# Attention stage: order of head means, squares, variances, query turns and x statistics

## The edit

Both head means (keys and queries) stand at the end of a unit, ahead of the spreading of the maxima; before, the second stood at the start of the next unit. Squares and variances stand in steps 0 and 1, not 1 and 2, 2 and 3, and the squares ahead of the exponentials. In groups 1 to 3 the queries are turned at step 9, not 11, and the two banks of the projections are taken in the other order. The sums are inverted after step 2, not 6, and the inverse is saved at step 14 in groups 0 to 2. The statistics of x are issued in two pieces, each at a step of its own. On GpSimd the bias of y is added between centring and head norm instead of last, and the small power for x stands between the two rotations.

```diff
--- before.py
+++ after.py
@@ -30,14 +30,14 @@
 QS_DONE = tuple(min(max(4 * (i - 1) // 3, 0), T * HG) for i in range(16))
 PROJECT_DONE = (4, 8, 9, 10, 12, 14, 15, 16, 16, 16, 16, 16, 16, 16, 16, 16)
 WEIGH_AT = (5, 7, 10, 13)
-TURN_AT, SAVE_AFTER = ((8, 11), (8, 10)), ((0, 1, 4, 7), (0, 1, 4, 7))
+TURN_AT, SAVE_AFTER = ((8, 11), (8, 9)), ((0, 1, 4, 7), (0, 1, 4, 7))
 OUT_DONE, ADD_AFTER = (0, 0, 1, 3, 4, 6, 8, 10, 12, 14, 16, 16, 16, 16, 16, 16), (4, 6, 8, 10)
 Z_AT, Z_HIGH_AT, Z_LOW_AFTER = (12, 12, 13, 13), (13, 13, 14, 14), (13, 13, 14, 14)
 MAX_AT, SAVE_MAX_AT = 14, 14
-X_NORM_AT, STATS_AFTER, FINAL_AFTER, SHIFT_AFTER = (6, 7, 8, 9), (5, 7), 9, 4
-VAR_AFTER, SQUARE_AT = (2, 3), (1, 2)
-TURN_HIGH_AT, TURN_LOW_AFTER = ((9, 12), (9, 11)), ((10, 13), (10, 12))
-INVERT_AFTER, INVERSE_AT, INVERSE_SAVE_AT, ATTN_HIGH_AT, ATTN_LOW_AFTER = 6, 11, 12, 0, 0
+X_NORM_AT, STATS_AFTER, FINAL_AFTER, SHIFT_AFTER = (6, 7, 8, 9), (3, 5, 6, 8), 9, 4
+VAR_AFTER, SQUARE_AT = (0, 1), (0, 1)
+TURN_HIGH_AT, TURN_LOW_AFTER = ((9, 12), (9, 10)), ((10, 13), (10, 11))
+INVERT_AFTER, INVERSE_AT, INVERSE_SAVE_AT, ATTN_HIGH_AT, ATTN_LOW_AFTER = 2, 11, (14, 14, 14, 12), 0, 0
 NB = 3
 SIDES = (1, 0)
 
@@ -386,16 +386,18 @@
                 if left >= 2:
                     for s in range(2):
                         centre(U + 2, s)
+                if g >= 2:
+                    for t in range(2 * (g - 2), 2 * (g - 1)):
+                        add_bias(b, t)
+                if left >= 2:
                     for s in range(2):
                         head_norm(U + 2, s)
+                if left >= 3:
+                    rotate(U + 3, 0)
                 if g == 3 and more:
                     x_rstd(b + 2)
                 if left >= 3:
-                    for s in range(2):
-                        rotate(U + 3, s)
-                if g >= 2:
-                    for t in range(2 * (g - 2), 2 * (g - 1)):
-                        add_bias(b, t)
+                    rotate(U + 3, 1)
 
             x_rstd(0)
             pool.wait_ge(load, 16 * len(loads))
@@ -434,11 +436,14 @@
             last.then_inc(split_done, 1)
             dve.wait_ge(split_done, 1)
 
-            def x_stats(b, t):
+            def x_variance(b, t):
 
                 if t == 0:
                     dve.wait_ge(x_in, 16 * (b + 1))
                 nc.vector.bn_stats(stats[:, t, :], z[:, t, :])
+
+            def x_stats(b, t):
+
                 nc.vector.scalar_tensor_tensor(scratch[:, :], z[:, t, :], 1.0, rh_w[:, :], ALU.mult, ALU.mult,
                                                accum_out=per_step[:, t:t + 1]).then_inc(dve_step, 1)
                 dve.wait_ge(dve_step, steps.next())
@@ -592,15 +597,15 @@
                         next_norm()
                     if left == 0 and i in SPLIT_AT:
                         next_lower(*SPLITS[SPLIT_AT.index(i)])
-                    if left >= 2 and i == 0:
-                        for s in range(0 if U == 0 else 1, 2):
+                    if U == 0 and i == 0:
+                        for s in range(2):
                             head_mean(U + 2, s)
                     if left >= 1:
                         for m in within(QS_DONE, i):
                             row_max(U + 1, m)
                     if left >= 3 and i in SAVE_AFTER[g > 0]:
                         t = SAVE_AFTER[g > 0].index(i)
-                        save_qkv(U + 3, (g + 3) % G, t, bank_t[0 if g == 0 else t % 2])
+                        save_qkv(U + 3, (g + 3) % G, t, bank_t[0 if g == 0 else (t + 1) % 2])
                     if i == ATTN_LOW_AFTER and counts(U):
                         attn_low(U - 1, (g - 1) % G)
                     for s in range(2):
@@ -610,7 +615,8 @@
                         if left >= 2 and i == TURN_LOW_AFTER[g > 0][s]:
                             turn_low(U + 2, s, bank_t[s])
                     if g >= 2 and more and i in STATS_AFTER:
-                        x_stats(b + 2, 2 * (g - 2) + STATS_AFTER.index(i))
+                        t, half = divmod(STATS_AFTER.index(i), 2)
+                        (x_stats if half else x_variance)(b + 2, 2 * (g - 2) + t)
                     if g == 3 and more and i == FINAL_AFTER:
                         x_final(b + 2)
                     if g == 0 and left == 4 and i == SHIFT_AFTER:
@@ -623,7 +629,8 @@
                     if i == INVERT_AFTER:
                         invert(U, g % 2)
                     if i == SAVE_MAX_AT and left >= 3:
-                        head_mean(U + 3, 0)
+                        for s in range(2):
+                            head_mean(U + 3, s)
                     if i == SAVE_MAX_AT and left >= 1:
                         spread_max(U + 1, (g + 1) % 2)
                     if i == T * HG - 1:
@@ -699,6 +706,7 @@
             last.then_inc(w_low, 1)
             head_mean(0, 0)
             for t in range(3):
+                x_variance(1, t)
                 x_stats(1, t)
             head_mean(0, 1)
             dve.wait_ge(bias_mm, 2)
@@ -711,6 +719,7 @@
             nc.vector.tensor_tensor(wo_lo[:, :, :], raw_out, wo_hi[:, :, :].bitcast(F32), ALU.subtract).then_inc(out_low, 1)
             for t in range(2, T):
                 save_qkv(1, 1, t, bank_t[t % 2])
+            x_variance(1, 3)
             x_stats(1, 3)
             turn_low(0, 0, bank_t[0])
             rotate(1, 0)
@@ -814,15 +823,16 @@
                     if left >= 1 and i >= 1:
                         for m in within(QS_DONE, i - 1):
                             sum_exps(U + 1, (g + 1) % 2, m)
+                    for s in range(2):
+                        if left >= 2 and i == SQUARE_AT[s]:
+                            square(U + 2, s)
                     for m in within(KS_DONE, i):
                         exps(U, m)
                     if i == ATTN_HIGH_AT and counts(U):
                         attn_hi(U - 1, (g - 1) % G)
-                    if i == INVERSE_SAVE_AT:
+                    if i == INVERSE_SAVE_AT[g]:
                         save_inverse(U)
                     for s in range(2):
-                        if left >= 2 and i == SQUARE_AT[s]:
-                            square(U + 2, s)
                         if left >= 2 and i == TURN_HIGH_AT[g > 0][s]:
                             turn_high(U + 2, s, bank_t[s])
                     for t in range(T):
@@ -964,7 +974,7 @@
                     if m == 0 and g == 1:
                         pe.wait_ge(zlo_done, T * (b + 2))
                     if t < one:
-                        if t == 1:
+                        if t == 0 and one == 2:
                             pe.wait_ge(nTlo_done, 2 * (U + 1) + 2)
                         elif counts(U):
                             pe.wait_ge(inverse_saved, U)
@@ -972,7 +982,7 @@
                             pe.wait_ge(nTlo_done, 2 * (U + 1) + 1)
                     else:
                         pe.wait_ge(qkv_saved, T * (U + 3) + t + 1 - one)
-                project(U + 3, (g + 3) % G, t, k, bank_t[t % one])
+                project(U + 3, (g + 3) % G, t, k, bank_t[0 if g == 0 else (t + 1) % 2])
 
             def turn_item(b, g, left, s):
 
@@ -984,7 +994,7 @@
                 elif g == 0 and s == 1:
                     pe.wait_ge(y_sum, T * b)
                 else:
-                    pe.wait_ge(qkv_saved, T * (U + 3) + (4 if g == 0 else 3 + s))
+                    pe.wait_ge(qkv_saved, T * (U + 3) + (4 if g == 0 else 4 - s))
                 turn_heads(U + 2, s, bank_t[s])
 
             def out_item(b, m):
```

## What the kernel has to compute

```python
# 16 heads of 32; b = 8 batches, c = 512 positions
kv = _ln(x, kvn_w, kvn_b) @ kv_w + kv_b            # k, v
q  = (_ln(x, qn_w, qn_b) @ q_w + q_b)              # per head
q, k = _rotary(q, x, ...), _rotary(k, x, ...)      # radius from x @ rh_w
qn, kn = _ln(q, ln_w, ln_b), _ln(k, ln_w, ln_b)    # over the 32 of a head
scores = einsum(qn, kn) / sqrt(32)
attn = softmax(scores)
x = _layernorm(x + (attn @ v) @ out_w + out_b)
```

## Where the time went without the edit

| | before |
|---|---|
| median of 3 runs | 2026.33 us |
| profiled execution, its own time | 2028.34 us |
| its span in the trace | 2026.5 us |
| mean granted TensorE clock | 0.95 |
| TensorE matmul busy | 1771.1 us (87%) |
| VectorE busy | 1477.8 us (73%) |
| ScalarE busy | 1260.5 us (62%) |
| GpSimd busy | 867.1 us (43%) |

### Its profile

The page is one execution under the profiler, slowest core; times in us unless marked ns, Lnnn a source line. Parts: engine busy times, 40 slices in busy tenths (PEclk is TensorE's granted clock), DMA queues, the critical chain, the costliest instruction groups (busy, mean ns, idle before and its releaser), DMA issues. The chain is left out here.

```text
span 2026.5 us, 26481 instructions
## 1 busy us (share of the span) xinstructions
PE 1771.1 (87%) x8648; PEld 1333.6 (66%) x8648; DVE 1477.8 (73%) x2915; ACT 1260.5 (62%) x2674; POOL 867.1 (43%) x802
## 2 busy tenths in 40 slices
PE   6788888988889888898878999999997999999972
PEld 5556665666656666566535888888786777777751
DVE  7768688686876868767655777777764688888876
ACT  3388677787877878777784322222224667777764
POOL 3678668676786767867630222222220000000000
PEclk9799999999999999999978999999998999999986
DMA  4222132321423213222144011111112011111111
GB/s 153 56 80 63 47 110 62 95 64 40 117 62 96 63 46 111 63 73 63 54 144 151 20 54 53 63 63 63 63 59 72 22 42 63 63 63 63 42 42 63
DMA packets 86184, 141.06 MB, mean 70 GB/s; under 512 B 16544, under 2 KB 19616, under 8 KB 86048
## 3 DMA queue, kind: packets, MB, share of 16 engines
q1 hardware_dynamic: 86048, 139.37, 22.7%
HBM read 63.82 MB, written 25.17 MB: 44 GB/s over the span
## 5 line engine op out<-in xcount | busy, mean ns | idle before, releaser
L526 DVE TENSOR_REDUCE a_neg_max<-a_max 128x1 fp32r<-128x512 f32 x512 | 340.6, 685 | 150.5 <-PE a_max L911 148.3
L796 ACT ACTIVATE a_probs<-a_exp 128x512 f32<-128x512 f32 x512 | 294.4, 606 | 206.2 <-PE a_exp L929 205.1
L775 ACT ACTIVATE a_max<-a_max,a_neg_max 128x512 f32<-128x512 f32 x512 | 346.7, 688 | 13.2 <-DVE a_neg_max L526 11.8
L911 PE MATMUL a_max<-a_stack 96*128 96x512 f32 x512 | 220.5, 457 | 85.6 <-ACT a_max L775 77.7
L368 POOL TENSOR_TENSOR a_rstd<-a_rstd,a_minus_half 128x16 f32<-128x16 f32 x64 | 185.9, 2905 | 96.5 <-DVE a_rstd L510 96.4
L886 PE MATMUL a_t<-a_w_hi,a_zT_hi 128*128 128x384 f32 x500 | 183.9, 368 | 36.4 <-DVE a_v L491 27.8
L911 PEld LDWEIGHTS a_max<-a_stack 96*128 96x128 f32 x512 | 99.3, 197 | 175.2 <-ACT a_max L775 130.4
L1717 POOL TENSOR_TENSOR f_yrstd<-f_yrstd,f_minus_half 128x4 f32<-128x4 f32 x8 | 11.0, 1376 | 473.5 <-DVE f_yrstd L1736 473.5
L929 PE MATMUL a_exp<-a_stack 100*128 100x512 f32 x512 | 191.7, 416 | 9.7 <-ACT a_probs L796 6.5
L887 PE MATMUL a_t<-a_w_lo,a_zT_hi 128*128 128x384 f32 x500 | 176.3, 353 | 0.0
L888 PE MATMUL a_t<-a_w_hi,a_zT_lo 128*128 128x384 f32 x500 | 176.1, 352 | 0.0
(11 more groups left out here) (282 smaller groups left out, 4823.6 us busy)
## 6 DMA issues: line engine op xcount, KB each, us to landing
a_stack<-a_nT_hi SPq DMA_DIRECT2D x512, 64.0 KB, 2.0
a_stack<-a_nT_lo SPq DMA_DIRECT2D x256, 64.0 KB, 2.0
a_z<-x SPq DMA_DIRECT2D x8, 1024.0 KB, 7.8
a_y<-x SPq DMA_DIRECT2D x8, 1024.0 KB, 5.6
r_xn<-x SPq DMA_DIRECT2D x8, 1024.0 KB, 5.5
r_cn<-ctx SPq DMA_DIRECT2D x8, 1024.0 KB, 7.8
x<-r_xn SPq DMA_DIRECT2D x16, 512.0 KB, 2.8
f_xn<-x SPq DMA_DIRECT2D x8, 1024.0 KB, 5.5
```

The lines of the kernel that those rows point to most:

```text
L526: nc.vector.tensor_reduce(neg_max[:, t, ROW + h:ROW + h + 1].bitcast(F32R), bank_max[i % NB][:, :], AX_X, ALU.max, negate=True).then_inc(m ...
L775: nc.scalar.activation(bank_max[i % NB][:, :], bank_max[i % NB][:, :], ACT.Exp, bias=neg_max[:, t, ROW + h:ROW + h + 1], accum_out=sums[:, ...
L796: nc.scalar.activation(probs[:, kt % 2, h, :], bank_exp[i % 2][:, :], ACT.Exp).then_inc(exp_done, 1)
L911: mm(bank_max[i % NB][:, :], stack[0:ROW, par, h, t * P:(t + 1) * P], stack[0:ROW, par, HG + h, :], start=True, stop=True).then_inc(score_ ...
```

## Timing with the edit

New time over old: 0.9986, so close to no change.

| | before | after |
|---|---|---|
| median | 2026.37 us (20 runs, 2022.92 to 2031.28) | 2022.95 us (20 runs, 2019.71 to 2027.36) |
| ratio to before | 1 | 0.9986, 95% interval 0.998 to 0.9992 |
| span of the profiled execution | 2026.5 us | 2019.8 us |
| mean granted TensorE clock | 0.95 | 0.941 |
| TensorE matmul busy | 1771.1 us | 1793.9 us |

What follows compares the result with a forecast made beforehand. TensorE was taken to bound the attention stage, busy 990 of 1130 us. Some 17 us at batch changes plus some 9 us over all units made 26, of which 22 were kept: 2004 us, range 1986 to 2026 us.

Steps and rivals of the forecast that it cites:

- The batch change: End of a batch: rotation ends 2 to 3 us sooner, saving 2.5 us at each of 7 changes, some 17 us.
- The even term: All units: two squares move into ScalarE's idle start, out of the dense steps; 0.3 us for each of 30, some 9 us.
- the x statistics were to cost VectorE the same: On VectorE, all units: x statistics cost the same but in smaller lumps, within the term of some 9 us.
- The opposite way: Second mean waits for rotation, squares stall ScalarE: 1 us per unit gives 2056 us, a third 2036; slower had chance 0.11.
- the head start: End of a batch: earlier query turn, with other moves, was to end the rotation 2 to 3 us sooner.

## Afterwards

### Why the prediction failed

**Main cause.** The change closed TensorE's gaps by about what was forecast, and TensorE's clock, at half speed for longer, took most of it back. Over 27 attention units its gaps fell from 106.0 to 80.8 us (843.1 less 737.1 busy, and 840.3 less 759.6), 25 us where the forecast sum was 26 (12.9 us in group 0, 5.0 in group 1, 9.8 in group 2 and -2.5 in group 3; that the sum comes so close is partly chance, as the forecast spread it otherwise). But matmul busy time rose by 22.5 us with no matmul added, and the units together came out only 2.8 us shorter. All of that rise lies in stretches at half clock: in them TensorE was busy for 48.9 us before and 87.3 after, in the rest for 688.2 and 672.2. The granted clock stood at half (1.2 GHz) for 91 us of these units and not 52. What that costs was measured in the changed kernel with seven matmuls added to each unit of groups 1 to 3, where one and the same unit ran with no fall, one and two falls of the clock: 28.54, 30.09 and 31.56 us, with the same gaps of 3.2 us, or 0.44 us for each microsecond at half clock. The 39 us more are therefore worth 17 us (an estimate from those rows; with the cheapest and the dearest fall seen it is 13 to 24), against 20 us that the change would have won at the old share of half clock. The whole kernel went from 2026.37 to 2022.95 us, ratio 0.9986 (0.998 to 0.9992).

The Trainium skill ("TensorE: Matmul & The Clock Gate", the part on the clock gate) says that a monitor in the chip sets the array's clock by how busy the engine has lately been, with half rate as the throttled state. On the levels the trace agrees: 1.00 and 0.50 are the only ones in which a stretch stays. What activity decides on a fall no run here settles.

**The batch change: right in mechanism, half in size.** The forecast was that GpSimd's last rotation would end 2 to 3 us sooner and that with both head means ahead of the spreading of the maxima VectorE would save the first projection in time, for 2.5 us at each of 7 batch changes. The rotation ends 5.4 us sooner, set against the normalising (1.4 us behind it before, 4.0 us ahead of it now). The wait of TensorE there fell from 2.67 to 0.49 us and the matmuls behind it from 0.52 to 0.34 us. But the matmuls ahead of it went from 0.35 to 0.52 us, since the clock now falls at the end of group 3, and group 0 became only 1.35 us shorter (43.67 and 42.32 us), 8 us over six batches.

**The even term: right in sign in two groups, and for another reason in one.** It was 0.3 us a unit from squares moved into ScalarE's idle time. Group 1 won 1.48 us a unit and group 2 0.26; ScalarE's waits for key scores fell from 200.3 to 158.0 us. Most of what group 1 won is not the squares': with nothing but the head means moved, in the kernel before, it already took 26.27 us and not 27.32, 1.05 us of the 1.48.

**The step that failed.** The forecast took each microsecond of gap closed as a microsecond won: its sum kept 22 of 26 us since "some waits come back elsewhere", and priced the matmuls between the gaps as fixed. The gaps did shrink by 25 us, and the matmuls took 22.5 us longer. Group 3, last of each batch, was taken to gain like the rest and lost 2.50 us a unit, 17.5 us in all: in whole batches its clock is 0.90 and was 1.00. The slow matmuls at the start of a batch (0.52 us for 0.35) were seen beforehand and their end counted as a gain; that the clock could fall at three other places in exchange was not considered.

**A second miss: the x statistics were to cost VectorE the same.** Their last lump on VectorE, seven small steps in group 3, took 2.7 us and not 1.5 beside GpSimd's rotation, which now falls at the same time, and TensorE waited 13.3 us in six batches for the low part of the turned queries, which VectorE takes behind that lump, a wait that was not there before. With the last five of the seven (the radius for the rotation) moved three steps later, the wait went and the kernel took 2017.62 us (ratio to before 0.9952, 0.9934 to 0.9971). That confirms 5 to 7 us of the missing gain. One small VectorE instruction took 0.79 us next to a rotation of GpSimd and 0.22 without. The Trainium skill ("SBUF — State Buffer", section "Who interferes with whom") has a port pair that GpSimd and some VectorE instructions take by exclusive lock. The rows fit that, as the small instruction and the rotation's end together, at 710.28 and 710.25 us, but no run here isolates it.

**The opposite way was no idle worry.** The means moved alone, in the kernel before, took 2038.63 us (1.0061, 1.0042 to 1.0079): VectorE waited up to 2.4 us for the rotation, TensorE's gap at the batch change grew from 2.67 to 4.90 us, and group 3 from 26.55 to 29.43 us. The early query turn alone took 2040.0 us (1.007). Taken out of the full change, the same early turn made no difference (2021.55 us). So neither part pays by itself. What ends the rotation sooner is among the other parts: the squares and variances a step or two sooner, the bias additions and the small power for x at new places on GpSimd, the sums inverted sooner, the statistics of x in pieces. Which of them it is was not tried.

**What stays open.** Why the clock now falls at the end of groups 1 to 3. The early query turn alone, in the kernel before, brought such falls in three batches; but in the changed kernel putting the query turn back did not stop it (81 us at half clock), nor did clearing the 2.2 us wait in group 3 (83 us). Seven added matmuls a unit, written to a free bank where TensorE waits for ScalarE, brought it from 91 to 53 us, but cost about 1.6 us a unit (an estimate, by the price above) and made the kernel 2041.72 us; in the unit with the same work the clock still fell in some batches and not in others. The price of a fall is measured; what decides on one is not.

**A slip in the reading.** The text took the queries of groups 1 to 3 to be turned two steps sooner, 9 for 11; it is one step, 9 for 10, so the head start that the forecast counted on for the rotation was partly not there. The rotation ended sooner all the same.

### What to carry to other kernels

When the engine that bounds a stage has a clock that can fall to half, read the granted clock by stage before adding up gaps: time won between its instructions can come back as longer instructions. Here idle time fell by 25 us and busy time rose by 22.5. Move an in-order instruction that waits for another engine only together with what makes that engine finish sooner; alone the same move cost 12 us here.

### What was unexpected of the hardware

The same unit of the same program, with the same 137 matmul records, took 28.54, 30.09 or 31.56 us in neighbouring batches as the granted clock was 1.00, 0.94 or 0.89. A clock at half speed for 3.4 us inside such a unit costs 1.5 us, and it can fall there in one batch and not in the next. In the changed kernel no wait of TensorE in whole batches was longer than 2.2 us, and its clock fell three times a batch all the same. Matmuls that nothing needed, added where TensorE waits up to 1.1 us for ScalarE, reduced the time at half clock from 83 to 25 us in the best case (the kernel with the radius steps moved), and it was still 7 us slower than without them (2024.31 for 2017.62 us).
